# A four-layer cross-attention kernel: bias rows in one partition and sent first, K=1 bias matmuls, the identity on its own semaphore, and an early one-column exponential on ScalarE

## The edit

ROWS becomes a tile of one partition; its load is the first of the queue and no longer waits for a memset, which is gone. The bias matmuls contract over one partition (K=1) instead of 128. The four bias matmuls of `kv1` become one over the whole bank, with the bias broadcast. The identity for the packed transposes gets its own semaphore, waited for ahead of the first transposes instead of ahead of the projections. ScalarE runs an exponential of one column as its first instruction.

```diff
--- before.py
+++ after.py
@@ -117,7 +117,7 @@
         W1 = sb("W1", [P, 3 * P])
         MAA2 = [sb(f"MAA2_{k}", [32 * n + 1, n, D]) for k, n in enumerate(MIX_TILES)]
         DEC2 = sb("DEC2", [64, D])
-        ROWS = sb("ROWS", [P, R_TOTAL])
+        ROWS = sb("ROWS", [1, R_TOTAL])
         BCR = sb("BCR", [P, 4, D])
         CV = sb("CV", [P, NC, len(COL)])
         ID = sb("ID", [P, P])
@@ -133,6 +133,7 @@
         KM = sb("KM", [P, B, NC + 1], F16)
         IDLE = sb("IDLE", [P, 2])
         IDLE_DVE = sb("IDLE_DVE", [P, 1])
+        IDLE_ACT = sb("IDLE_ACT", [P, 1])
 
 
         XC = sb("XC", [P, B, 2, D])
@@ -235,12 +236,12 @@
         w1_in = ctx.enter_context(nc.semaphore("w1_in"))
         w2_in = ctx.enter_context(nc.semaphore("w2_in"))
         w3_in = ctx.enter_context(nc.semaphore("w3_in"))
-        rows_zero = ctx.enter_context(nc.semaphore("rows_zero"))
+        idh_in = ctx.enter_context(nc.semaphore("idh_in"))
         set_dve = ctx.enter_context(nc.semaphore("set_dve"))
         set_pool = ctx.enter_context(nc.semaphore("set_pool"))
         set_gate = ctx.enter_context(nc.semaphore("set_gate"))
         block = ctx.enter_context(nc.Block())
-        N_W0, N_W1, N_W2, N_W3 = 2, 4, 3, 10
+        N_W1, N_W2, N_W3 = 4, 3, 10
 
         class Count:
 
@@ -258,7 +259,7 @@
 
         def row(name, a=0, b=None):
             lo, hi = R_COLS[name]
-            return ROWS[:, lo + a:(hi if b is None else lo + b)]
+            return ROWS[0:1, lo + a:(hi if b is None else lo + b)]
 
         def vec(name, n):
             return CV[:, n, COL[name]:COL[name] + 1]
@@ -301,11 +302,10 @@
                 sp.dma_start(STC3[:, c, :, :], turned[c, :, 0:NC, 0:2]).then_inc(lane_sem[c]["rows_in"], 16)
 
             W_O0, W_L2, W_L3 = W_COLS["o0"][0], W_COLS["kv2"][0], W_COLS["maa1"][0]
+            sp.dma_start(ROWS[0:1, :], rows[:, 0:R_TOTAL]).then_inc(bias_in, 16)
             lane_first(0)
             sp.dma_start(W[:, :, 0:W_O0], wv[:, :, 0:W_O0]).then_inc(w0_in, 16)
-            sp.wait_ge(rows_zero, 1)
-            sp.dma_start(ROWS[0:1, :], rows[:, 0:R_TOTAL]).then_inc(bias_in, 16)
-            sp.dma_start(IDH[:, :], ident_h).then_inc(w0_in, 16)
+            sp.dma_start(IDH[:, :], ident_h).then_inc(idh_in, 16)
             lane_masks(0)
             lane_first(1)
             sp.dma_start(KMR[:, :, :], key_masks).then_inc(km_in, 16)
@@ -346,7 +346,7 @@
             def add_bias(dst, bias):
 
 
-                mm(dst, ONES[:, :], bias, start=True, stop=False)
+                mm(dst, ONES[0:1, :], bias, start=True, stop=False)
 
             def project(dst, lhs, weights, biased=False):
 
@@ -388,12 +388,13 @@
                 pe.wait_ge(bias_in, 16)
                 add_bias(bank(2)[:, 0:D], row("bq0"))
                 add_bias(bank(3)[:, 0:P], row("bkv0"))
-                pe.wait_ge(w0_in, 16 * N_W0)
+                pe.wait_ge(w0_in, 16)
                 pe.wait_ge(sem["cxt_in"], 16)
                 project(bank(2)[:, 0:D], [CXT[:, c, NC + n, :] for n in range(NC)], [wcol("q0", n) for n in range(NC)], biased=True)
                 project(bank(3)[:, 0:P], [CXT[:, c, n, :] for n in range(NC)],
                         [wcol("kv0", n) for n in range(NC)], biased=True).then_inc(sem["proj0"], 1)
                 yield bank(0)
+                pe.wait_ge(idh_in, 16)
                 pe.wait_ge(sem["lo0"], at("lo0", 1))
                 turn_packed(0, flat(QN0[:, c, :, :])).then_inc(sem["qt0_t"], 1)
                 yield bank(1)
@@ -424,10 +425,12 @@
                 pe.wait_ge(sem["max_read0"], at("max_read0", 3))
                 pe.wait_ge(w1_in, 16 * N_W1)
                 pe.wait_ge(sem["xc_in"], 16)
+                add_bias(bank(3).rearrange("p (k a o) -> p k a o", k=2, a=2),
+                         row("bkv1").rearrange("p (k o) -> p k o", k=2)[:, :, None, :].broadcast_to([1, 2, 2, P]))
                 for a in range(2):
-                    for k, dst in enumerate((bank(3)[:, P * a:P * a + P], bank(3)[:, D + P * a:D + P * a + P])):
-                        add_bias(dst, row("bkv1", P * k, P * k + P))
-                        last = mm(dst, XC[:, c, 1, P * a:P * a + P], W1[:, P + P * k:2 * P + P * k], start=False, stop=True)
+                    for k in range(2):
+                        last = mm(bank(3)[:, D * k + P * a:D * k + P * a + P], XC[:, c, 1, P * a:P * a + P], W1[:, P + P * k:2 * P + P * k],
+                                  start=False, stop=(a + k == 2))
                 last.then_inc(sem["kv1"], 1)
                 yield
                 pe.wait_ge(sem["nm0"], at("nm0", 1))
@@ -503,7 +506,7 @@
                 yield bank(2)
 
 
-                add_bias(bank(2)[:, 0:2 * P].rearrange("p (a o) -> p a o", a=2), row("bq1")[:, None, :].broadcast_to([P, 2, P]))
+                add_bias(bank(2)[:, 0:2 * P].rearrange("p (a o) -> p a o", a=2), row("bq1")[:, None, :].broadcast_to([1, 2, P]))
                 pe.wait_ge(sem["x1"], at("x1", 1))
                 for a in range(2):
                     last = mm(bank(2)[:, P * a:P * a + P], X1[:, c, P * a:P * a + P], W1[:, 0:P], start=False, stop=(a == 1))
@@ -784,6 +787,9 @@
             def copy(o, a, scale=1.0):
                 return act.activation(o, a, ACT.Copy, scale=scale)
 
+            act.wait_ge(set_dve, 1)
+            act.activation(IDLE_ACT[:, :], ONES[:, 0:1], ACT.Exp)
+
             def sequence(c):
                 sem = lane_sem[c]
                 own = Count()
@@ -1007,7 +1013,6 @@
             tt = pool.tensor_tensor
             SPARE = IDLE[:, 1:2]
 
-            pool.memset(ROWS[:, :], 0.0).then_inc(rows_zero, 1)
             pool.memset(NHALF[:, :], -0.5)
             pool.memset(IDLE[:, :], 0.0)
             for tile in MAA2:
```

## The program it belongs to

```python
def reference(x, ctx_2048, mask0, mask1, mask2, ...):
    # layer 0: 32 query heads, 8 key/value heads of 8 dimensions, residual, layer norm
    q = x @ Wq + bq
    k = ctx @ Wk + bk
    v = ctx @ Wv + bv
    scores = einsum('bkgld,bksd->bkgls', q, k) * scale + mask0
    out = (softmax(scores) @ v) @ Wo + bo
    x = layer_norm(out + x) * gamma + beta
    # layer 1: attention over 256 channels' columns, 16 heads of 8; mean and deviation
    q = einsum('oc,bct->bot', Wq, x) + bq
    k = einsum('oc,bct->bot', Wk, ctx) + bk
    v = einsum('oc,bct->bot', Wv, ctx) + bv
    attn = softmax(where(mask1, (q * scale) @ k, -inf))
    mean, ex2 = attn @ v, attn @ (v * v)
    x = instance_norm(x, mask1) * sqrt(relu(ex2 - mean * mean)) + mean
    # layer 2: 16 heads of 16, keys and values from layer_norm(ctx)
    x = x + tanh(gate) * (attention(x @ Wq.T, a @ Wk.T, a @ Wv.T) @ Wo.T)
    # layer 3: token shift, mixing, a linear recurrence over 128 tokens, gated output, feed-forward
    return layer3(x, ctx)
```

## The kernel as it stood

| | us |
|---|---|
| time before, median of 3 | 189.28 (188.74 to 189.29) |
| span of the profiled execution, slowest core (core 0) | 187.5 |
| spans of the 8 cores | 182.0 to 187.5 |
| core 0, busy: TensorE / VectorE / ScalarE / GpSimd | 161.4 / 122.2 / 90.7 / 38.8 |
| core 0, 15 to 20 us: TensorE busy of 5.00, granted clock | 2.05, 1.00 |
| core 0, 20 to 25 us: TensorE busy of 5.00, granted clock | 3.66, 0.53 |

### Its profile

How to read it: one execution, slowest core, us unless ns; L and a number is a source line. 1 busy time by engine, 2 the same in 40 slices (tenths; PEclk the granted TensorE clock), 3 DMA queues, 4 the chain that set the end, 5 groups by cost and what they waited for, 6 DMA issues and landing times.

```text
span 187.5 us, 3296 instructions; the slowest of 8 cores (182.0 to 187.5 us)
## 1 busy us (share of the span) xinstructions
PE 161.4 (86%) x1310; PEld 105.7 (56%) x1321; DVE 122.2 (65%) x244; ACT 90.7 (48%) x184; POOL 38.8 (21%) x75
## 2 busy tenths in 40 slices
PE   6986489889998898798989699899979999698893
PEld 2853465546543453353436355567968978594381
DVE  5079449653679879940236875468499648999732
ACT  0277358995391268089883065425700044401271
POOL 8300001000117013400000000114145802530460
PEclk9999669999999999999999999999995557955999
DMA  6679895000000000000000000000000000000001
GB/s 166 175 194 176 207 306 168 3 3 5 0 0 0 3 0 0 3 0 0 3 0 0 3 0 3 0 0 0 7 2 0 0 0 0 3 0 0 0 0 56
DMA packets 5237, 6.98 MB, mean 37 GB/s; under 512 B 2563, under 2 KB 4067, under 8 KB 4966
## 3 DMA queue, kind: packets, MB, share of 16 engines
q1 hardware_dynamic: 5222, 6.78, 14.4%
HBM read 6.51 MB, written 0.26 MB: 36 GB/s over the span
## 4 chain that ended last, share of the span: by engine, by line
PE 47%; DVE 32%; ACT 14%; issue 4%; POOL 1%; DVEq 0%; ACTq 0%
PE PB L354 16%; DVE NM L1247 9%; PE PB L776 5%; DVE PROB L1367 5%; DVE NM L1165 4%; PE PB L370 3%; ACT PROB L847 3%; PE PB L691 3%; PE PB L748 3%; ACT PROB L899 3%; PE PB L349 3%; PE PB L364 2%; ACT PB L785 2%; PE PB L549 2%; PE PB L375 2%
## 5 line engine op out<-in xcount | busy, mean ns | idle before, releaser
L776 PE MATMUL PB<-OPEN 128*128 128x512 bf16 (+1 forms) x139 | 32.5, 353 | 2.4 <-DVE OPEN L1103 1.6
L776 PEld LDWEIGHTS PB<-OPEN 128*128 128x128 bf16 x149 | 13.5, 102 | 12.3 <-issue 6.6
L1037 POOL TENSOR_TENSOR RSTD<-VE,NHALF 128x1 f32<-128x1 f32 x6 | 3.3, 554 | 81.8 <-DVE VE L1134 81.8
L899 ACT ACTIVATE PROB<-PB 128x512 f32<-128x512 f32 x32 | 17.0, 602 | 6.3 <-PE PB L549 6.3
L1247 DVE TENSOR_REDUCE NM<-PB 128x4 f32<-128x1024 f32 x16 | 18.4, 1219 | 0.4 <-PE PB L531 0.4
L785 ACT ACTIVATE PB<-M 128x512 f32<-128x512 f32 (+1 forms) x18 | 14.0, 787 | 3.3 <-DVE NM L1165 1.5
L748 PE MATMUL PB<-GSEL,PROB 128*128 128x16 f32 x64 | 12.0, 329 | 2.9 <-POOL PROB L1078 2.8
L1367 DVE TENSOR_TENSOR_SCAN PROB<-WS,PROB 128x512 f32<-128x512 f32 x8 | 13.7, 1715 | 0.3
L748 PEld LDWEIGHTS PB<-GSEL,PROB 128*128 128x128 f32 x64 | 11.5, 273 | 4.1 <-POOL PROB L1078 3.5
L349 PE MATMUL PB<-ROWS,ONES 128*128 128x128 f32 (+1 forms) x32 | 9.0, 383 | 3.0 <-DVE CH L1181 2.9
L785 ACT ACTIVATE QN<-PB 128x512 f16<-128x512 f32 (+1 forms) x10 | 6.0, 598 | 10.7 <-PE PB L354 9.0
(11 more groups left out here) (210 smaller groups left out, 318.1 us busy)
## 6 DMA issues: line engine op xcount, KB each, us to landing
W<-in_wall SPq DMA_DIRECT2D x1, 2272.0 KB
W<-in_wall SPq DMA_DIRECT2D x1, 1024.0 KB, 13.8
CXT<-in_turned SPq DMA_DIRECT2D x2, 256.0 KB, 4.3
XC<-in_xc_in SPq DMA_DIRECT2D x2, 256.0 KB, 6.1
BCR<-in_bcast SPq DMA_DIRECT2D x1, 512.0 KB, 12.8
W<-in_wall SPq DMA_DIRECT2D x1, 384.0 KB, 3.4
M<-in_masks SPq DMA_DIRECT2D x2, 128.0 KB, 4.7
W<-in_wall SPq DMA_DIRECT2D x1, 256.0 KB, 7.2
```

Of the source, the lines that this page charges most:

```text
L776: mm(free, OPEN[:, 0:P], OPEN[:, 0:free.shape[-1]], start=True, stop=True)
L899: act.activation(PROB[:, c, u % 8, :], bank(u % 2), ACT.Exp).then_inc(sem["exp_done1"], 1)
```

## A guess before measuring

Core 0's span sets the time, its layer-1 projections waiting for BCR. 1.28 us saved less 1.28 absorbed, plus 0.1 (BCR earlier) and 0.1 (merged bias): about 0.2 off, 189.28 to 189.1 us; range 187.7 to 189.9.

## On the chip

Run time went up by 3.0%.

| | us |
|---|---|
| before, median of 4 in this comparison | 189.28 (188.74 to 190.06) |
| after, median of 4 | 194.6 (194.14 to 196.07) |
| ratio, 95% interval | 1.0297 (1.0223 to 1.037) |
| profiled execution after: its time, span of its slowest core (core 6) | 194.14, 192.4 |
| spans of the 8 cores, before / after | 182.0 to 187.5 / 187.2 to 192.4 |

A forecast was written before the change was run, and what follows sets the result against it.

The forecast's parts named there:

- priced a K=1 matmul by its columns and gave it nothing: Bias matmuls on TensorE: K=1 streams as many columns as K=128, so no gain or cost was counted.
- the early table load is absorbed: Lane 0's front: ScalarE's 1.28 us table load leaves it, but only lengthens TensorE's wait for BCR before the layer-1 projections.
- a core without that wait gains up to 1.28 us: Layer-1 projections on a core like core 3, released by DVE: gains up to 1.28 us, but core 0 sets the time.
- rows sent first start nothing earlier: Start of the kernel: keep-warm matmuls hold TensorE until 5.61 us, biases follow at once, so earlier rows gain nothing.
- the merged bias is worth 0.1 us: Layer-1 bias matmul on TensorE: merged, it keeps its 512 columns and saves 0.1 us for both lanes together.
- The way to slower that the prediction named, 190.1 us,: Before layer-1 projections: TensorE idles 1.28 us longer, its clock falls earlier or recovers later, costing 1 us; slower 0.15.

## Review

### Why the prediction was wrong

The forecast was 189.1 us, no change; the kernel took 194.6 us instead of 189.28.

**Main cause.** Contracting the bias matmuls over one partition instead of 128 makes the kernel slower. That alone, on the kernel before, took 196.62 us (ratio 1.0395, 1.036 to 1.043). The whole change with 128 partitions put back took 188.44 us (ratio 0.9959, 0.9921 to 0.9998). Between that and the change's own 1.0297 lie 3.4%, some 6.4 us. Most of it goes with TensorE's clock: with K=1 matmuls the engine is occupied as long as with the full ones, but its clock is lower. Averaged over the cores of one execution, TensorE ran 48.2 us at 1.2 GHz instead of 35.6, and the mean span grew from 185.3 to 190.1 us. A matmul takes twice as long there, so the 12.6 us could cost at most 6.3. With the biases over 32 partitions instead of one the row count changes as often, with 5.9 us less at half clock and 2.3 us less of mean span: 0.38 us for each microsecond at half clock. By that, an estimate from single executions, the clock's part in the 4.4 us by which the mean span grew from the kernel with 128 partitions put back (185.7 us) to the change is 4.0. The time stood in three places. At the start, where K=1 biases follow the keep-warm matmuls, full clock came after 9.5 us instead of 6.6, on one core after 17.7. Around the layer-1 projections the half-clock time grew from 4.7 to 9.0 us, and with only that bias at K=1, all others over 128 partitions, the kernel took 190.29 us. Near 65 us five cores fell to half clock, and four of them again near 110 us, where none had done so in the kernel before; inside one execution, a stage of 4.00 us took 5.37 on a core with such a stretch.

**The step that failed.** The prediction priced a K=1 matmul by its columns and gave it nothing. Column for column that holds: at full clock, the four pieces of a first bias (two f32 matmuls) took 0.92 us against 0.82, and the 0.1 us is a weight load that is not hidden. What it missed is what the engine does around them. The trace of before held a warning: from 20 to 25 us the granted clock was 0.53, so it already fell in this kernel, and work that holds it up had a price. The Trainium skill, page "TensorE: Matmul & The Clock Gate", section "Why this matters for your kernels", has a single K=32 matmul take the same time as a K=128 one. By that, the biases over 32 partitions would cost nothing. The instruction's time agrees (the four pieces took 1.65 us at half clock with 32 rows and with one, and 1.65 with 128 where they had waited for ROWS first), but the kernel with 32 partitions took 190.37 us against 188.44, and the measurement decides. The same page, section "What's actually happening", says that the throttled state is the default and that activity releases it. The trace agrees: the kernels' first matmuls run at half clock (0.43 us from start to start for 512 columns, 0.22 later). The runs add to it that being busy isn't all: with 32 rows in the biases the clock came up 3.8 us later on average than with 128, with all else the same.

**A second cost, smaller by the estimate above.** Where the row count changes, the next weights don't load under the running matmul. With K=1 alone on the kernel before, the layer-1 stage alternates 1 and 128 rows: a step took 0.72 us instead of 0.43 at half clock and 0.41 instead of 0.22 at full clock, and the stage 5.62 instead of 3.54 at half clock. The change itself has eight groups of bias matmuls, so 16 such changes, some 3 us of TensorE's time at 0.19 us each; this is an estimate, and not all of it lies where TensorE sets the pace. The merged bias spares 12 of the 28 changes, which is one reason why K=1 alone (196.62 us) was worse than the whole change (194.6). The Trainium skill, page "TensorE: Matmul & The Clock Gate", section "Step-by-step: what each phase is for", says that weight loads are pulled ahead of running matmuls if their row groups don't conflict or if they go to the background buffer; the pulls with equal row counts agree with it, and at the changes of row count the trace shows none. In the change itself this cost is bounded: with 32 rows there are the same changes, and everything together cost 1.9 us there (190.37 less 188.44), clock included. The two runs were made apart; by their ratios to the kernel before it is 2.3 us. The 4.2 us from 32 rows to one came with 5.9 us more at half clock, 3.8 of them new in the middle of the kernel; the load order and the memset also differ between these two kernels, and how the time divides wasn't measured. Part of it is the metric: the slowest core counts, and the spans spread from 187.2 to 192.4 us with K=1, from 186.2 to 188.6 with 32 rows.

**That the early table load is absorbed: right, though by more waits than were named.** With the early exponential alone the kernel took 189.36 us, ratio 1.0000 (0.9968 to 1.0032). The prediction put the wait at the load of BCR, 512 KB that the layer-1 projections wait for; part of the gain is lost sooner, as VectorE waits for the key masks (9.7 us on the slowest core after the change, so that its step on the queries started at 9.92 us, against 10.23 on the slowest core before). The layer-1 stage then started when BCR had landed: issued at 8.32 us, 12.1 us to landing, start at 20.51 us.

**That a core without that wait gains up to 1.28 us: not seen.** After the change core 3, whose layer-1 stage had started at 19.82 us, started it at 23.61 us, with VectorE as releaser: its front ran at half clock and ended later than with the table load in it.

**That rows sent first start nothing earlier: right on the slowest core, wrong on two others.** In the trace of before, core 1 waited 0.96 us for ROWS after the keep-warm matmuls and began its biases at 6.57 us, and core 4 at 5.65; after the change all cores began at 5.0 to 5.54 us.

**That the merged bias is worth 0.1 us: not resolved.** Alone it took 189.56 us, ratio 1.0013 (0.9979 to 1.0048).

**The way to slower that the prediction named, 190.1 us,** had the right engine and the wrong cause: longer idle time ahead of the layer-1 stage. The idle time did grow once the front was earlier: with the change but biases over 128 partitions, core 0 idled 3.92 us there instead of 2.87, and the half-clock time before 34 us was 6.0 us on average instead of 4.7. But that kernel took 188.44 us, so it cost nothing that can be measured. In the change itself the slowest core idled less, 2.31 us.

**Left open.** The half-clock stretch near 110 us stands far from any bias matmul. Four of the five cores with one near 65 us had it; with the merged bias alone, over 128 partitions, two cores had a single one between 102 and 109 us, so it doesn't need K=1. With K=1 alone on the kernel before, most of the middle stretches stood elsewhere, between 39 and 45 us. What sets their place wasn't tried. At the start and around layer 1 it is also open whether the unused rows or the weight loads that no longer overlap hold the clock down, as 32 rows have both; only the stretches in the middle tell the two apart, for they came with one row and not with 32. All kernels also have score matmuls over 24 and 27 rows, and their part in the clock wasn't tried. Nor was it tried to keep K=1 and make up for it with keep-warm matmuls.

### What to carry to other kernels

Don't price a matmul by its columns alone where the granted clock of its stage already falls: contracting over few rows saved no time in the instruction here, and cost the clock of what stood around it. A tile of zeros that seems to waste 127 partitions may be what holds the clock, and here it also let the next weights load under the running matmul. After any change to TensorE's work, compare granted clock and instructions per window on all cores, as a busy TensorE at half clock looks healthy in the busy share.

### What was not expected of the hardware

- TensorE's granted clock fell with the row count of a few bias matmuls, though the engine was no less busy (13.09 of 16 us from 18 to 34 us on the slowest core, against 11.60 before). With all else the same, bias matmuls over 128 and 32 rows gave 188.44 and 190.37 us, and over one row (with the bias rows loaded first) 194.6 us; the mean time at half clock was 37.7, 42.3 and 48.2 us. Whether the unused rows do it, or the weight loads left uncovered at each change of the row count, is separated only for the step from 32 rows to one, which has the same changes.
- 32 rows delayed the clock at the start as much as one row (9.2 and 9.5 us to the first full clock, 5.5 with 128 rows), but did not bring the stretches between 34 and 125 us (0.0 against 3.8 us).
- A weight load overlaps the running matmul when both have 128 rows, and does not between 1 or 32 and 128 rows: with one row, 0.43 against 0.72 us from start to start at half clock and 0.22 against 0.41 at full clock, for 128 f32 columns.
